# Triangular inverse of a delta-rule layer: where the long filter's products stand in a step on TensorE

## What was changed

In the loop over the steps on TensorE `long_fir(i)` moves from behind A(i) to the head of the step, ahead of T(i). Nothing else changes; the same instructions are issued, with the same operands and waits, and the programs of the other engines are the same.

```diff
                 for i in range(STEPS):
+                    long_fir(i)
                     transposes(i)
                     pe.wait_ge(bd_ready, i + 1)
                     if i < NG:
...
                     product(pe, banks[i % 2], lambda t, a: ATP[:, i % NG, t * P + a * C:t * P + (a + 1) * C], i % 2).then_inc(z_psum, 1)
-                    long_fir(i)
                     if i > 0:
                         second(i - 1)
                 second(STEPS - 1)
```

## What the kernel has to compute

```
A = -jnp.tril(jnp.einsum('bhncd,bhned->bhnce', kb, k), -1)
T = solve_triangular(eye - A, jnp.broadcast_to(eye, A.shape), lower=True)
u = T @ v
w = T @ kb
...
branches = [_fir(v, fir_s), _fir(v, fir_l), delta_o, v]
```

## The kernel as it stood

| | us |
|---|---|
| median of 3 runs | 488.82 (488.55 to 490.86) |
| the profiled execution, its own time | 484.09 |
| its span from first to last instruction | 482.3 |
| A(0) starts, S(15) starts in the span | 170.2, 233.3 |

### One profiled run, no edit

How to read it: one execution, slowest core, us unless ns; L and a number is a source line. 1 busy time by engine, 2 the same in 40 slices (tenths; PEclk the granted TensorE clock), 3 DMA queues, 4 the chain that set the end, 5 groups by cost and what they waited for, 6 DMA issues and landing times. The chain is left out here.

```text
span 482.3 us, 13250 instructions
## 1 busy us (share of the span) xinstructions
PE 404.3 (84%) x5089; PEld 321.4 (67%) x5089; DVE 293.0 (61%) x808; ACT 242.1 (50%) x522; POOL 132.5 (27%) x172
## 2 busy tenths in 40 slices
PE   2767999979995998798888999998999884339994
PEld 2566999765564977576676777667444474329994
DVE  4962455357883578697874555557386785615551
ACT  2605676566593288779542112002567655126762
POOL 5479455400002089211010000001200033414554
PEclk9999999978898579999997999999999957559998
DMA  7846452130000000000000000000900011255400
GB/s 260 235 144 131 131 139 55 44 87 1 1 0 3 4 3 4 5 4 4 4 3 1 1 0 1 1 1 14 317 20 1 1 44 45 96 141 140 112 30 6
DMA packets 25853, 26.92 MB, mean 56 GB/s; under 512 B 7414, under 2 KB 20131, under 8 KB 25792
## 3 DMA queue, kind: packets, MB, share of 16 engines
q1 hardware_dynamic: 21136, 18.63, 14.1%
q0 software_dynamic: 3008, 6.34, 4.1%
q10 hardware_dynamic: 1648, 1.10, 0.9%
HBM read 17.48 MB, written 9.49 MB: 56 GB/s over the span
## 5 line engine op out<-in xcount | busy, mean ns | idle before, releaser
L1260 DVE TENSOR_TENSOR d_BD<-bank,quarter 128x2048 f32<-128x2048 f32 x16 | 36.6, 2288 | 11.2 <-PE bank L903 11.1
L1117 ACT ACTIVATE d_BD<-d_TP 32x512 f32<-32x512 f32 x64 | 40.6, 635 | 0.9
L1770 POOL DMA_INDIRECT xsort<-xr,big x16 | 15.4, 964 | 68.2 <-DVE big L1905 64.2
L134 ACT ACTIVATE hT<-bank,w1s 128x128 f32<-128x128 f32 x92 | 26.2, 368 | 13.6 <-PE bank L99 13.6
L134 ACT ACTIVATE firT<-bank,firT 128x128 f32<-128x128 f32 x92 | 26.2, 368 | 12.7 <-PE bank L99 12.7
L80 POOL DMA_INDIRECT out<-room x23 | 22.6, 983 | 32.2 <-DVE room L165 31.6
L1760 POOL TENSOR_TENSOR m_DSQ<-room 128x512 f32<-128x512 f32 x4 | 4.1, 1042 | 93.0 <-POOLq L910 92.6
L80 POOL DMA_INDIRECT xnext<-Y,xs x23 | 22.6, 982 | 23.1 <-DVE Y L165 22.5
L1315 DVE TENSOR_TENSOR d_TT<-bank,blk 128x128 f32<-128x128 f32 x64 | 16.5, 291 | 18.4 <-PE bank L1053 18.4
L99 PE MATMUL bank<-xT,w1s 128*128 128x128 f32 x184 | 26.2, 289 | 0.0
L99 PE MATMUL bank<-room,firT 128*128 128x128 f32 x184 | 25.5, 284 | 0.0
(11 more groups left out here) (359 smaller groups left out, 981.7 us busy)
## 6 DMA issues: line engine op xcount, KB each, us to landing
big<-in_L_ffn_w SPq DMA_DIRECT2D x2, 2048.0 KB, 10.1
xs<-xsort SPq DMA_DIRECT2D x23, 129.0 KB, 2.1
room<-xsort SPq DMA_DIRECT2D x23, 129.0 KB, 2.1
xr<-in_L_attn_x SPq DMA_DIRECT2D x4, 256.0 KB, 5.4
xr<-xnext SPq DMA_DIRECT2D x4, 256.0 KB, 3.8
xsort<-pad SPq DMA_DIRECT2D x5, 129.0 KB, 5.3
xsort<-pad ACTq DMA_DIRECT2D x4, 129.0 KB, 4.7
xsort<-big ACTq DMA_DIRECT2D x4, 129.0 KB, 3.4
```

The costliest lines, as they stand in the source:

```text
L134: act.activation(hT[:, t % 2, j, :], pH[t % 2][:, j * P:(j + 1) * P], ACT.Gelu, bias=w1s[:, t % NB, F + j:F + j + 1]).then_inc(h_ready, 1)
L1117: cp = act.activation(spread_dst(i % 2, a), blocks(TP[a * C:(a + 1) * C, i % NG, :]), ACT.Copy)
L1260: ve.tensor_tensor(BD[:, 2 + i % 2, :, :].rearrange("p s (a n) -> p s a n", n=C), all_blocks(banks[i % 2][:]), mask, ALU.mult).then_inc(z_ ...
L1770: gp.indirect_dma_start(xsort, bass.IndirectOffsetOnAxis(pos[:, t:t + 1], 0), xr[:, t, :], None).then_inc(scattered, 16)
```

## Measured

The edit saved 1.1% of the run time.

The changed kernel took 483.87 us (median of 4 runs, 483.15 to 484.46) and the kernel before 488.69 in the same comparison: a ratio of 0.9891, 95% interval 0.9858 to 0.9924. Forecast were 484.7 us and a range of 481.3 to 487.3.

The account below looks back on a forecast made before the run. Three engines were about balanced in ordinary steps; every fourth was set by the chain A, F, FL, BD, A. Terms -4.44 + 0.33 = -4.11 us took 488.82 to 484.7 us, range 481.3 to 487.3.

Parts of the forecast that it names:

- The wait ahead of FL: ScalarE's idle time for the filter at steps 3, 7, 11 goes: 1.16, 1.78 and 1.50, together 4.44 us won.
- S behind A needs no cover: On TensorE, T and A alone hide VectorE's mask, with 0.92 us left, so S directly behind A costs nothing.
- The rival that ended slower: S waits for VectorE's mask in each of 15 steps; a mask 1.35 us later gives 491.2 us; chance 0.04.
- The start: F(0) ahead of T(0) at low clock makes A(1) late by 0.33 to 0.58 us; 0.33 taken.
- The stops: TensorE waits with no shown cause, 2.1 us in the stage: change taken as 0, bounds 2.1 lost or won.
- the stops eat it: Stops in the stage cost 2.1 us, giving 486.8, no measurable change; chance 0.17 shared with added low stretch and no effect.
- One for one to the end: What follows the 16 steps consumes their inverses, so a gain in the stage passes to the end in full.
- The low stretch of the clock at 256 us: Behind the stage: may go missing, 3.4 us less, 481.3, chance 0.05; or another is added, 488.1, within the shared 0.17.
- The total: Whole kernel: 4.1 us saved, from 488.82 to 484.7 us, 0.8% faster.

Follow-up runs that it names:

- second and third executions: Both kernels profiled again, nothing edited: stage 63.42 and 62.65 us for the changed kernel, 65.07 and 63.95 for the kernel before.
- the first pair: The first profiled executions of the kernel before and the changed kernel: 484.09 and 484.46 us, stages 64.55 and 62.83 us.
- the third execution of before: The kernel before, nothing edited, profiled once more: 485.32 us, stage 63.95 us.
- the second changed: The changed kernel, nothing edited, run and profiled again: ratio 0.9939 to the kernel before, stage 63.42 us.
- the third changed: The changed kernel, nothing edited, run and profiled once more: ratio 0.9978 to the kernel before, stage 62.65 us.
- eight executions of three orders of work: Three of the kernel before, three of the changed kernel, two of the kernel before with copy FL one step later on ScalarE (ratios 0.9893 and 0.9997).

## Review

### Why the prediction was right, and where it was not

- **The wait ahead of FL**: right in mechanism and size. 4.50 us of idle time on ScalarE went, the steps into A(4), A(8), A(12) took 3.83, 3.96 and 3.89 us (3.99 forecast), TensorE's idle time there 0.55 (0.62 forecast) in the first and none in the others, where stops fill it.
- **S behind A needs no cover**: right. In the steps S(i - 1) never waits for a mask but at the end, where the wait is 1.5 us as F(15) no longer fills it, and A(15) to S(15) is 3.50 us (3.57 before). The rival that ended slower did not occur.
- **The start**: +0.33. From the first piece to A(1) it took 5.91 us (170.07 to 175.98) against 5.34 (168.78 to 174.12), so +0.57, the upper bound: the clock rose at 175.9, as T(1) ended, not near its start. In the second and third executions it was 5.60 and 5.41, against 5.34 and 5.39 for before; over the three pairs the mean is +0.28.
- **The stops**: this is the step that failed. I set their change to 0 "since the number of instructions and their pace in the stage are the same". The pace was not: the kernel asked for the same instructions in less time, and from A(4) on they took the same 43 to 44 us as before. S(15) started at 232.90, where 229.2 was forecast, or 230.5 with the 1.3 us by which this execution entered the stage later. They went from a mean of 1.95 to 4.55 us, +2.6, beyond the bound of 2.1. With that term the sum is -4.44 + 0.33 + 2.6 = -1.5, and the stage measured -1.6; the closeness is partly luck, since the cheaper pair A and S (0.11 a step) and pieces stretched without an idle row are not in that sum. The rival "the stops eat it" was the true one for the stage (its 2.1 us against 2.6). It was priced too low, because it counted stops by the cover that they lose and not by a limit on the pace.
- **One for one to the end**: not testable to a microsecond. From S(15) to the end of the span it took 249.0 us before and 249.8 after in the first pair, and 248.2, 248.2 and 251.1 in the third execution of before, the second changed and the third changed. The low stretch of the clock at 256 us was missing in the first and second changed executions and in the third of before, and was there again, at 257.8, in the third changed one. So it comes and goes with either order, and in the first pair its absence did not bring the 3.4 us at which the rival priced it.
- **The total**: 4.8 us against 4.1 forecast, of which 1.6 is shown in the stage. The other 3.2 stay open; they are of the size by which two comparisons of the same kernel differed (0.9971 and 0.9887), and the changed kernel's three ratios (0.9891, 0.9939, 0.9978) average 0.994, those two 0.993. That the number was met is luck. A forecast from the true mechanism would have been 487.2 us and "the same".

### What to carry to other kernels

An engine's idle time inside a stage may be time in which its instructions arrive. Before pricing a removed wait at its length, look for "issue" rows in the steps without a wait and for their cadence: if a stop comes once in every fixed number of instructions, count the instructions of a step, because a shorter step turns the wait into stops, and only fewer, larger instructions give the time. Here halving the filter's matmuls made the stage 7 us shorter, where reordering gave 1.6. And run the unchanged kernel against itself before believing a ratio within 1% of 1.

### What the runs showed of the hardware

- Steps of 68 fp32 matmuls on TensorE took 42.9 to 43.8 us for the eleven from A(4) to A(15), 3.9 each, in eight executions of three orders of work, although single steps took 3.24 to 3.37; with 52 or 40 matmuls (changed order) the same loop ran at 3.21 and 3.36 without one stop.
- TensorE's instructions came in transfers of 16 KB, 0.9 to 1.4 us long; in the first changed execution each started 2.5 to 2.9 us behind the end of the one ahead.
- S directly behind A, a product of the same shape, starts 0.90 us behind A's start; F, a piece of another shape, starts 1.01 us behind it.
- Idle times of 2.7 us ahead of A(4), A(8) and A(12) (ahead of the first TensorE was busy 1.01 of 4.00 us) were each followed by a fall of the clock to 1.2 GHz and about 1.3 us of loss; idle times of 1.5 to 1.7 us in the same places of before were not.
- A ScalarE copy of 128x512 out of PSUM takes 0.60 us, and the next independent one started 0.49 us behind its start.
- The same kernel against itself, twice, gave 0.9971 and 0.9887.
